# Mixture-of-experts stage: slots split by a token's first and second choice, tiles of 256 instead of 512

### What is the reference?

```python
probs = jax.nn.softmax(tokens @ router_w.T, axis=-1)
rw, re = jax.lax.top_k(probs, 2)
rw = rw / jnp.maximum(rw.sum(-1, keepdims=True), 1e-12)
combine = jnp.zeros((N, E)).at[jnp.arange(N)[:, None], re].set(rw)
out = tokens
for e in range(8):
    h = jax.nn.gelu(tokens @ w1[e] + b1[e], approximate=False)
    out = out + combine[:, e:e + 1] * (h @ w2[e] + b2[e])
```

### Which lines change?

Each choice of a token gets a half of the slots of its own: first choices fill the first 39 tiles of 256 slots, second choices the other 39. `y` becomes two tensors, so the results of the first choices can be gathered while the second half is computed. Tokens are loaded 16 tiles ahead, weights and results 4. SyncE loads the weights, at an address that it reads from SBUF, on the queue that also carries the residual's loads and the stores of `y`. The buffers of `uT` and `h` in PSUM become double. In `route`, the counts and prefix sums are kept apart by choice, so they are twice as wide.

```diff
-SLOT_TILE = 512
-SLOT_TILES = (TOP * TOKENS + EXPERTS * (SLOT_TILE - 1)) // SLOT_TILE
+SLOT_TILE = 256
+HALF_TILES = (TOKENS + EXPERTS * (SLOT_TILE - 1)) // SLOT_TILE
+HALF_SLOTS = HALF_TILES * SLOT_TILE
+SLOT_TILES = TOP * HALF_TILES
...
 # route
-        sums = a.sb("sums", [P, 2, SHIFT + MT, EXPERTS])
+        sums = a.sb("sums", [P, 2, SHIFT + MT, TOP, EXPERTS])
...
-            step(dve.tensor_tensor(sums[:, 0, SHIFT:, :], chosen[:, 0, :, :], chosen[:, 1, :, :], ALU.add))
+            for c in range(TOP):
+                step(dve.tensor_copy(sums[:, 0, SHIFT:, c, :], chosen[:, c, :, :]))
             by, src = 1, 0
             while by < MT:
-                ins = dve.tensor_tensor(sums[:, 1 - src, SHIFT:, :], sums[:, src, SHIFT:, :],
-                                        sums[:, src, SHIFT - by:SHIFT - by + MT, :], ALU.add)
+                ins = dve.tensor_tensor(sums[:, 1 - src, SHIFT:, :, :], sums[:, src, SHIFT:, :, :],
+                                        sums[:, src, SHIFT - by:SHIFT - by + MT, :, :], ALU.add)
...
 # experts
+    U_AHEAD, W_AHEAD, Y_AHEAD, PAIRED = 16, 4, 4, 32
+    GATHER_AT = HALF_TILES + U_AHEAD + 2
+    ADD_AT = HALF_TILES + 7
+    RESULTS = [(c, t) for c in range(TOP) for t in range(MT)]
...
         def _(pool):
+            def gather(m):
+                c, t = RESULTS[m]
+                if t == 0:
+                    for s in range(Y_AHEAD):
+                        pool.wait_ge(y_out[s], 16 * len(range(s, (c + 1) * HALF_TILES, Y_AHEAD)))
+                if m >= PAIRED:
+                    pool.wait_ge(added, m - PAIRED + 1)
+                pool.indirect_dma_start(pair_y[:, m % PAIRED, :], None, y[c], at(pair_slot[:, c, t:t + 1])
+                                        ).then_inc(pair_in[m % PAIRED], 16)
             for j in range(T):
-                s = j % 4
-                if j >= 4:
-                    pool.wait_ge(turned, j - 3)
+                s = j % U_AHEAD
+                if j >= U_AHEAD:
+                    pool.wait_ge(turned, j - U_AHEAD + 1)
                 for b in range(TB):
                     n = TB * j + b
                     pool.indirect_dma_start(u_sb[:, s, b, :], None, u, at(slot_token[:, n:n + 1])).then_inc(u_in[s], 16)
-                if j >= 4:
-                    pool.wait_ge(y_done, j - 3)
-                pool.indirect_dma_start(w_sb[:, s, :], None, wrows, at(tile_row[:, j:j + 1])).then_inc(w_in[s], 16)
-            for s in range(3):
-                pool.wait_ge(y_out[s], 16 * len(range(s, T, 3)))
-            for t in range(MT):
...
+                if j >= GATHER_AT:
+                    gather(j - GATHER_AT)
+            for m in range(T - GATHER_AT, len(RESULTS)):
+                gather(m)
...
         def _(sp):
+            def load_weights(j):
+                row = sp.value_load(tile_row[0:1, j:j + 1], min_val=0, max_val=(EXPERTS - 1) * P)
+                sp.dma_start(w_sb[:, j % W_AHEAD, :], wrows[bass.ds(row, P), :]).then_inc(w_in[j % W_AHEAD], 16)
+            for j in range(W_AHEAD):
+                load_weights(j)
             for k in range(LOADS):
                 some = slice(k * MT // LOADS, (k + 1) * MT // LOADS)
                 sp.dma_start(acc[:, some, :], tiles[0][:, some, :]).then_inc(base_in, 16)
             for j in range(T):
                 sp.wait_ge(y_done, j + 1)
-                sp.dma_start(y_tiles[:, TB * j:TB * (j + 1), :], y_sb[:, j % 3, :, :]).then_inc(y_out[j % 3], 16)
+                half, n = divmod(j, HALF_TILES)
+                sp.dma_start(y_tiles[half][:, TB * n:TB * (n + 1), :], y_sb[:, j % Y_AHEAD, :, :]).then_inc(y_out[j % Y_AHEAD], 16)
+                if j + W_AHEAD < T:
+                    load_weights(j + W_AHEAD)
...
         def _(dve):
+            def add(m):
+                c, t = RESULTS[m]
+                if m == 0:
+                    dve.wait_ge(base_in, 16 * LOADS)
+                dve.wait_ge(pair_in[m % PAIRED], 16 * (m // PAIRED + 1))
+                if c:
+                    dve.wait_ge(added, m - MT + 1)
+                dve.scalar_tensor_tensor(acc[:, t, :], pair_y[:, m % PAIRED, :], pair_w[:, c, t:t + 1], acc[:, t, :],
+                                         ALU.mult, ALU.add).then_inc(added, 1)
             for j in range(T):
...
+                if j >= ADD_AT:
+                    add(j - ADD_AT)
+            for m in range(T - ADD_AT, len(RESULTS)):
+                add(m)
```

More of the change, by code:

```diff
@@ L63 @@
 TILE_AT = TOKEN_AT + TOKENS // P
-PART_AT = TILE_AT + SLOT_TILES
-ORDER_AT = PART_AT + 1
+ORDER_AT = TILE_AT + HALF_TILES
 MARKS = ORDER_AT + EXPERTS
@@ L2016, in route @@
         SHIFT = MT // 2
-        sums = a.sb("sums", [P, 2, SHIFT + MT, EXPERTS])
-        ends = a.sb("ends", [P, 2, EXPERTS // 2 + EXPERTS])
-        count = a.sb("count", [P, 4, EXPERTS])
+        sums = a.sb("sums", [P, 2, SHIFT + MT, TOP, EXPERTS])
+        ends = a.sb("ends", [P, 2, TOP, EXPERTS // 2 + EXPERTS])
+        count = a.sb("count", [P, 4, TOP, EXPERTS])
         slot = a.sb("slot", [P, TOP, MT])
@@ L2024, in route @@
         high = a.sb("high", [P, TOP, MT])
-        begun = a.sb("begun", [P, SLOT_TILES, EXPERTS])
-        expert = a.sb("expert", [P, SLOT_TILES])
+        begun = a.sb("begun", [P, TOP, HALF_TILES, EXPERTS])
+        expert = a.sb("expert", [P, TOP, HALF_TILES])
         listed = a.sb("listed", [P, SLOT_BLOCKS])
@@ L2033, in route @@
         uT_ps = a.ps("uT_ps", [P, 2, DC, 2, P])
-        count_ps = a.ps("count_ps", [P, 2, EXPERTS])
+        count_ps = a.ps("count_ps", [P, 2, TOP * EXPERTS])
         list_ps = a.ps("list_ps", [P, SLOT_BLOCKS])
@@ L2085, in _ @@
             pool.memset(ones[:, :], 1.0).then_inc(preset, 1)
-            pool.memset(sums[:, 0, :, :], 0.0).then_inc(preset, 1)
-            pool.memset(sums[:, 1, :, :], 0.0).then_inc(preset, 1)
-            pool.memset(ends[:, :, :], 0.0).then_inc(preset, 1)
+            pool.memset(sums[:, 0, :, :, :], 0.0).then_inc(preset, 1)
+            pool.memset(sums[:, 1, :, :, :], 0.0).then_inc(preset, 1)
+            pool.memset(ends[:, :, :, :], 0.0).then_inc(preset, 1)
             for k in range(NP):
@@ L2139, in _ @@
             pe.wait_ge(totals_ready, 1)
-            pe.matmul(count_ps[:, 0, :], marks_sb[:, TRI_AT:TRI_AT + P], sums[:, 0, SHIFT + MT - 1, :],
+            pe.matmul(count_ps[:, 0, :], marks_sb[:, TRI_AT:TRI_AT + P], sums[:, 0, SHIFT + MT - 1, :, :],
                       start=True, stop=True)
-            pe.matmul(count_ps[:, 1, :], ones[:, :], sums[:, 0, SHIFT + MT - 1, :], start=True, stop=True
+            pe.matmul(count_ps[:, 1, :], ones[:, :], sums[:, 0, SHIFT + MT - 1, :, :], start=True, stop=True
                       ).then_inc(counted, 1)
@@ L2307, in _ @@
                                    ALU.mult))
+            CHOICES = TOP * EXPERTS
+            counts = count.rearrange("p n c e -> p n (c e)")
             dve.wait_ge(counted, 1)
[L2312 to L2316, removed]
+            step(dve.tensor_scalar(counts[:, 0, :], count_ps[:, 1, :], float(SLOT_TILE - 1), None, ALU.add))
+            step(dve.tensor_copy(whole[:, 0, 0:CHOICES], counts[:, 0, :]))
+            step(dve.tensor_scalar(whole[:, 1, 0:CHOICES], whole[:, 0, 0:CHOICES], SLOT_TILE - 1, None, ALU.bitwise_and))
+            step(dve.tensor_copy(counts[:, 1, :], whole[:, 1, 0:CHOICES]))
+            step(dve.tensor_tensor(counts[:, 2, :], counts[:, 0, :], counts[:, 1, :], ALU.subtract))
             HALF = EXPERTS // 2
-            step(dve.tensor_copy(ends[:, 0, HALF:], count[:, 2, :]))
+            step(dve.tensor_copy(ends[:, 0, :, HALF:], count[:, 2, :, :]))
             by, src = 1, 0
             while by < EXPERTS:
-                ins = dve.tensor_tensor(ends[:, 1 - src, HALF:], ends[:, src, HALF:],
-                                        ends[:, src, HALF - by:HALF - by + EXPERTS], ALU.add)
+                ins = dve.tensor_tensor(ends[:, 1 - src, :, HALF:], ends[:, src, :, HALF:],
+                                        ends[:, src, :, HALF - by:HALF - by + EXPERTS], ALU.add)
                 src = 1 - src
@@ L2325, in _ @@
                 step(ins)
[L2326 to L2332, removed]
+            ending = ends[:, src, :, HALF:]
+            step(dve.tensor_tensor(count[:, 3, :, :], ending, count[:, 2, :, :], ALU.subtract))
+            step(dve.tensor_tensor(counts[:, 3, :], counts[:, 3, :], count_ps[:, 0, :], ALU.add))
             for c in range(TOP):
+                step(dve.tensor_tensor(above[:, :, :], sums[:, 0, SHIFT:, c, :],
+                                       count[:, 3, c, :].unsqueeze(1).broadcast_to([P, MT, EXPERTS]), ALU.add))
                 step(dve.tensor_tensor(probs[:, :, :], above[:, :, :], chosen[:, c, :, :], ALU.mult))
                 step(dve.tensor_reduce(slot[:, c, :], probs[:, :, :], AX.X, ALU.add))
-            step(dve.tensor_scalar(slot[:, :, :], slot[:, :, :], -1.0, float(SLOTS - 1), ALU.add, ALU.min))
```

(102 more changed lines are left out.)

### What does the profiler show before the change?

The page is one execution under the profiler, slowest core; times in us unless marked ns, Lnnn a source line. Parts: engine busy times, 40 slices in busy tenths (PEclk is TensorE's granted clock), DMA queues, the critical chain, the costliest instruction groups (busy, mean ns, idle before and its releaser), DMA issues. The chain is left out here.

```text
span 13763.3 us, 257138 instructions
## 1 busy us (share of the span) xinstructions
PE 12922.9 (94%) x97380; PEld 11648.7 (85%) x97380; DVE 11597.0 (84%) x13074; ACT 11256.6 (82%) x13047; POOL 8364.8 (61%) x5488
## 2 busy tenths in 40 slices
PE   8999879999999999999999999999999998989975
PEld 6878669999999999999999999999978766878863
DVE  3444679999999999999999999999978787878842
ACT  3323569999999999999999999999967677889931
POOL 0000279999999999999999999999800000000056
PEclk9999989999999999999999999999999999999977
DMA  3010442232232233233223223313200004510065
GB/s 105 16 34 16 142 135 79 75 92 89 67 92 89 67 90 94 67 87 95 67 86 95 79 72 98 93 55 101 64 29 26 29 28 181 219 35 25 6 213 178
DMA packets 1124554, 1138.76 MB, mean 83 GB/s; under 512 B 119520, under 2 KB 993056, under 8 KB 1115744
## 3 DMA queue, kind: packets, MB, share of 16 engines
q1 hardware_dynamic: 1054736, 901.72, 21.4%
q0 software_dynamic: 69456, 233.27, 5.5%
HBM read 726.23 MB, written 408.62 MB: 82 GB/s over the span
## 5 line engine op out<-in xcount | busy, mean ns | idle before, releaser
L1892 ACT ACTIVATE distances_diff<-distances_aq,distances_aks 128x1024 f32<-128x1024 f32 x7680 | 7998.2, 1140 | 168.3 <-DMA distances_aq<-rows 123.9
L1853 PE MATMUL distances_d_ps<-ident,distances_diff 128*128 128x128 f32 x61440 | 7218.8, 276 | 112.6 <-ACT distances_diff L1892 107.7
L1853 PEld LDWEIGHTS distances_d_ps<-ident,distances_diff 128*128 128x128 f32 x61440 | 6700.3, 141 | 565.2 <-ACT distances_diff L1892 508.3
L1812 POOL TENSOR_TENSOR distances_p_acc<-distances_p_acc,distances_p_max 128x1024 f32<-128x1024 f32 x2048 | 4887.7, 2387 | 71.7
L1908 DVE SCALAR_TENSOR_TENSOR distances_m_ps<-distances_bq,distances_dks,distances_m_ps 128x1024 f32<-128x1024 f32 x2560 | 3287.3, 1284 | 29.0 <-DMA distances_bq<-rows 26.7
L1908 DVE SCALAR_TENSOR_TENSOR distances_m_ps<-distances_fq,distances_dks,distances_m_ps 128x1024 f32<-128x1024 f32 x2560 | 3289.2, 1285 | 7.7 <-DMA distances_fq<-rows 3.9
L1807 POOL TENSOR_SCALAR distances_p_max<-distances_pq,distances_pks 128x1024 f32<-128x1024 f32 x2048 | 2280.2, 1119 | 3.9 <-DMA distances_pq<-rows 3.1
L747 POOL DMA_DIRECT2D attended<-l_o x64 | 45.6, 713 | 1523.0 <-DVE l_o L960 1450.7
L421 PE MATMUL attend_o_ps<-attend_v,attend_t 128*128 128x256 f32 x4096 | 957.6, 380 | 0.0
L379 POOL DMA_DIRECT2D t<-attend_o x64 | 34.6, 541 | 1316.4 <-DVE attend_o L505 1316.4
L421 PEld LDWEIGHTS attend_o_ps<-attend_v,attend_t 128*128 128x128 f32 x4096 | 748.9, 190 | 87.2
(11 more groups left out here) (258 smaller groups left out, 15995.3 us busy)
## 6 DMA issues: line engine op xcount, KB each, us to landing
dist<-distances_d SPq DMA_DIRECT2D x512, 512.0 KB, 3.6
distances_d<-dist SPq DMA_DIRECT2D x256, 512.0 KB, 5.4
l_s<-dist SPq DMA_DIRECT2D x32, 4096.0 KB, 12.1
distances_aq<-rows SPq DMA_DIRECT2D x80, 1536.0 KB, 15.7
distances_fq<-rows SPq DMA_DIRECT2D x32, 1536.0 KB, 9.0
distances_bq<-rows SPq DMA_DIRECT2D x32, 1536.0 KB, 10.7
parts<-project_sT POOLq DMA_DIRECT2D x32, 1152.0 KB, 5.7
distances_pq<-rows POOLq DMA_DIRECT2D x16, 1536.0 KB, 7.9
```

Of the source, the lines that this page charges most:

```text
L1812: pool.tensor_tensor(p_acc[:, u, :], p_acc[:, u, :], p_max[:, n % 3, :], ALU.add).then_inc(sum_done, 1)
L1853: mm = pe.matmul(d_ps[:, par, t * P:(t + 1) * P], src[:, t * P:(t + 1) * P], ident[:, :], is_transpose=True, start=start and t * P % BANK ...
L1892: act.activation(diff[:, (N_SCALAR * g + n) % TURN, :], aq_sb[:, n, :], ACT.Abs, bias=aks_sb[:, half, t, n:n + 1], scale=0.5).then_inc(abs ...
```

### How long did it take before?

| | us |
|---|---|
| median of 3 runs | 13763.69 |
| profiled execution | 13764.98 |
| its span | 13763.3 |
| chain that ended last: first to last piece of `experts` shown | from 13281.67 |
| last output product ends, VectorE takes it | 13592.33 |

### What happened to the run time?

The kernel needs nearly the same time, 0.14% less.

| | us |
|---|---|
| median before, same chip | 13763.42 |
| median after | 13744.2 (13732.6 to 13756.03) |
| ratio | 0.9986, 95% interval 0.998 to 0.9992 |
| span of the profiled execution after | 13739.9 |

The account below looks back on a forecast made before the run. The prediction took TensorE to bound the tiles, then GpSimd's result gathers the end, without overlap. Its terms: 13764 - 80 (gathers) + 8 (unevenness) + 12 (stall) + 7 (routing) = 13711 us, given as 13710, range 13684 to 13746.

Parts of the forecast that it names:

- TensorE's time for the tiles stays: In the tiles: slots and TensorE's columns are kept, so 3.89 us for a half-size tile and no change in the sum.
- 80 us go from the end, 64 gathers of results at 1.25 us: After the last tile: only 64 of 128 result gathers remain, the others sent during the second half; 80 us saved.
- The fifth weight load waits behind the residual's rows, 12 us: At the start: the fifth weight load stands behind 8.4 MB of base rows in its queue, an estimated 12 us stall.
- Doubled weight traffic costs 8 us of unevenness: In some 20 tiles beside result gathers: transfers need 4.11 us, over TensorE's 3.89 us pace; estimated 8 us with unevenness.
- 7 us more in routing: In routing: prefix sums twice as wide cost 4.2 us more, with the other added steps 7 us.
- The strongest way to the other side: In all 78 tiles: doubled weights come late, 5.1 us instead of 3.89, 94 us more, ending at 13797 us; slower: 0.08.

Follow-up runs that it names:

- run 16: Not a follow-up run: in "which now run 16 tiles ahead", "run" is a verb; the change loads tokens 16 tiles ahead.

### Why was the prediction right in direction and wrong in size?

The main cause of the gain is that the gathers of the first choices' results run during the second half's tiles: the part behind the last output product fell from 171.0 to 102.9 us. With all gathers put behind the last tile, and the rest of the change kept, that part took 169.4 us and the kernel 1.0033 times the time before. The main cause of the missing gain is that weights arrive late, once by 24.5 us and then by a little in many tiles: the tiles took 355.1 us instead of 302.7, a loss of 52 us. With weights loaded eight tiles ahead instead of four, the residual's loads cut into 32 pieces behind the weights, and the adds spread over the tiles, the same bytes moved, the tiles took 303.8 us and the kernel 0.9945 times the time before.

The forecast was 13710 us, and 13744.2 were measured, 2 us inside the upper end of the range. That is partly luck: without 6.4 us that the prediction did not have, the last point below, the time would lie above the range. The prediction gave a chance of 0.82 to "faster" and 0.10 to a time within 0.2%; the gain was 0.14%, the case given the smaller chance.

Point by point:

- *TensorE's time for the tiles stays.* This held. An unhindered tile of 256 takes 3.89 us, half of the 7.78 us of a tile of 512.
- *80 us go from the end, 64 gathers of results at 1.25 us.* The count and the price held, but 68 us went. Some 10 us were lost on a step that the prediction lacked: one add for each tile leaves 33 adds of the first half behind the last tile; VectorE runs them back to back for 13.14 us, and GpSimd's next gather takes 10.72 us instead of 0.95. With the adds spread so that none is left over, the end took 92.9 us, 78 less than before.
- *The fifth weight load waits behind the residual's rows, 12 us.* The mechanism was right, the term mis-sized: 24.5 us. The rows' last piece landed only at 13318.9, and the weights, asked for at 13311.9, were used at 13322.2. The rows did not have the DMA engines to themselves: from 13273.4 to 13319 their queue moved 11.43 MB, which is 250 GB/s, and the queue of the token gathers, which now run 16 tiles ahead, 4.66 MB, with the DMA engines' share at 1.05. The prediction priced the rows' queue at 337 GB/s and gave no working for its 12 us. That the token gathers slowed the rows is read from the trace; a run with fewer tokens ahead was not made. SyncE itself stands still meanwhile: it is held 29.1 us in issuing the four loads of rows and 8.56 us in the store behind them, and only then asks for the weights. The Trainium skill, "DMA: Bandwidth & Descriptors", section "Queues, rings and completion order", says that each DMA engine consumes a queue's descriptors in ring order. The trace agrees: the weights, asked for 7 us before the rows had landed, were used 3.3 us behind them. By that order, asking sooner would have gained some 3 us at most. With the residual's loads spread in small pieces behind the weights the stall was gone.
- *Doubled weight traffic costs 8 us of unevenness.* This is the step that failed in kind. Behind the stall 74 tiles took 315 us, where 74 x 3.895 = 288 would do: 27 us, some 2 of them in the first products after the stall. The prediction took the rates of before, 284 and 337 GB/s for the two queues, as fixed prices of a byte, asked whether a tile's bytes fit into 3.89 us, and found too many only in the tiles beside a gather of results. They were no limit: the same traffic passed at 324 GB/s with weights eight tiles ahead, and at 353 GB/s with the residual spread beside it, without TensorE waiting. Nor were the gathers of results the main cause: with all of them behind the last tile the tiles took 348.7 us, 6 less. What counts is the lead. A weight load starts when the tile four before it has been taken by VectorE and its store has been issued. At full pace that is 6.35 us before the load's own tile begins, and a load lands in a median of 6.6 us. So a load of median length makes its tile late, and the next load is asked for later too. With loads cut to 60% they landed in 4.7 us and the late tiles nearly vanished, which looks like a limit of bytes; with eight tiles ahead they vanished with every byte moved.
- *7 us more in routing.* It was 5.3 us. The six steps of the prefix sums went from 4.2 us to 7.4, so 3.2 us more where 4.2 were forecast.
- *Not forecast:* the first hidden product came 6.4 us sooner after the first gather of tokens. TensorE transposes the first two tiles ahead of it. Their tokens now come with four gathers, the last sent 3.9 us after the first. Before, they came with eight and one gather of weights between them, the last sent 10.2 us after the first.

The strongest way to the other side, weights late in every tile, was named and it is what happened in part: behind the stall the mean tile took 4.25 us (314.7 / 74), where 5.1 us was the loss case and 3.89 us the forecast.

In the trace the late tiles are shown as waiting, 12.2 us in all, for ScalarE's copy of the transposed tokens. That copy is the next tile's, which this hidden product doesn't need; it is only the last event before. With weights eight tiles ahead and the same copies that wait disappears, so it was the weights'.

### What carries over to other kernels?

When more is to be loaded for each tile, count the lead beside the bytes: the time from the event that frees a buffer to the use of its next content must exceed a load's landing time under the new traffic, with room for the slow ones (here it was 6.35 us against a median of 6.6). A large load must not stand ahead of small urgent ones in one queue; cut it in pieces behind them. When work is hidden under a loop, look at what of it is left over at the loop's end, and whose next step it stands in front of.

### What did the runs show of the hardware that was not expected?

- A train of 33 two-input adds on VectorE made one gather of GpSimd last 10.72 us instead of 0.95, though each add takes 0.4 to 0.48 us. The gather ended only when all of them were through, and with the adds spread over the tiles the longest gather took 1.08 us. The Trainium skill, "SBUF — State Buffer", section "Who interferes with whom", says that a VectorE instruction with two SBUF inputs contends with a GpSimd instruction that reads SBUF. The trace agrees that the gather, which takes its row numbers from SBUF, stands still; it shows a train of instructions holding it off, and not a single one. One gather did get through in 0.94 us at 13638.34, 0.74 us after the adds began; why that one passed is open and was not tried further.
- The issue of a load can hold its engine: of four loads of 2 MB in a row the first took SyncE 0.84 us to issue and the other three 28.2 us, while a load of 641 KB among the tiles takes 0.36 us.
- The share of busy DMA engines did not tell what was left: 0.88 at 287 GB/s in the change, where TensorE was busy 298 of 315 us; 0.96 at 324 GB/s with weights eight tiles ahead; 1.01 at 353 GB/s with the residual and the adds spread as well, where TensorE did not stand idle in 260 us.
